# Copies of a transposed group in the order high, low, whole, and layer 1 of a group issued ahead of the transposes two groups on

## The diff under test

In the copies of a group, ScalarE's whole copy now waits for VectorE's subtract, and the subtract no longer waits for the whole copy (the very last group keeps its old order). TensorE frees a bank for the next transposes on the whole copy instead of on the subtract. In every tile but the last, layer 1 of entry n is issued before the transposes of entry n+2, not after them.

```diff
--- before.py
+++ after.py
@@ -271,6 +271,8 @@
             def copy_whole(t, g):
                 if g == 0:
                     wait(act, round_done, (t - 1) * ROUNDS)
+                if not (t == LAST and g == GROUPS - 1):
+                    act.wait_ge(group_low_done, t * GROUPS + g + 1)
                 f0 = g * FEATS
                 nc.scalar.activation(emb[t % 2][:, :, f0:f0 + FEATS].rearrange("p b f -> p f b"),
                                      bank_of(t, g), ACT.Copy).then_inc(group_copied, 1)
@@ -384,7 +386,8 @@
                     for n in range(FEATS * g, FEATS * (g + 1)):
                         weight_low(n)
                 dve.wait_ge(group_high_done, s + 1)
-                dve.wait_ge(group_copied, s + 1)
+                if t == LAST and g == GROUPS - 1:
+                    dve.wait_ge(group_copied, s + 1)
                 nc.vector.tensor_tensor(emb_low[:, s % SPLIT, :, :], bank_of(t, g),
                                         emb_high_f32[:, s % SPLIT, :, :], ALU.subtract).then_inc(group_low_done, 1)
 
@@ -517,7 +520,7 @@
                 if before == "pairs":
                     pe.wait_ge(inter_low_done, before_t)
                 else:
-                    pe.wait_ge(group_low_done, before_t * GROUPS + before + 1)
+                    pe.wait_ge(group_copied, before_t * GROUPS + before + 1)
 
             def transpose_group(t, g):
 
@@ -545,7 +548,7 @@
                 for c in chunks:
                     pe.wait_ge(last_placed, 2 + c)
                     if c == 0:
-                        pe.wait_ge(group_low_done, t * GROUPS + GROUPS - 1)
+                        pe.wait_ge(group_copied, t * GROUPS + GROUPS - 1)
                     nc.tensor.transpose(by_sample(last_pairs_bank[c][0:K_PAIR, :]), chunk_columns(c),
                                         identity[:]).then_inc(pairs_transposed, 1)
 
@@ -627,17 +630,17 @@
                 for n in SEQUENCE:
                     if (t, n) not in ORDER:
                         continue
-                    ahead_t, ahead = ORDER[ORDER.index((t, n)) + 2]
-                    if ahead == "pairs":
-                        transpose_pairs(ahead_t - 1)
-                    else:
-                        transpose_group(ahead_t, ahead)
                     if n == "pairs":
                         if t == 1:
                             pe.wait_ge(w_low_done, len(STAGED))
                         layer1_pairs(t - 1)
                     else:
                         layer1_group(t, n)
+                    ahead_t, ahead = ORDER[ORDER.index((t, n)) + 2]
+                    if ahead == "pairs":
+                        transpose_pairs(ahead_t - 1)
+                    else:
+                        transpose_group(ahead_t, ahead)
                     if n in (0, 1, 2) and t >= 1:
                         pair_products(t - 1, n + 1)
                     if n == 3 and t >= 2:
```

## The program it belongs to

```python
e = jnp.stack([tbl_0[ids[:, 0]], ..., tbl_26[ids[:, 26]]], axis=1)   # (2048, 27, 128), f32
interactions = jnp.einsum('bfd,bgd->bfg', e, e)
z = concatenate([e.reshape(2048, -1), interactions[:, triu_i, triu_j]], axis=1)
h = concatenate([z, dense_ctx], axis=1)           # (2048, 3823)
h = maximum(h @ W_top1 + b_top1, 0.0)             # 512 wide
h = maximum(h @ W_top2 + b_top2, 0.0)             # 256 wide
y = h @ W_top3                                    # (2048, 1)
```

## Baseline

| what | before |
|---|---|
| time, median of 3 runs | 575.24 us |
| time of the profiled execution | 575.17 us |
| its span in the trace | 573.0 us |
| TensorE matmuls busy | 509.3 us (89%) |
| GpSimd busy (432 gathers, mean 956 ns) | 413.3 us (72%) |
| ScalarE, VectorE busy | 245.4, 229.8 us |
| copy to `emb_high`, to `emb`, subtract to `emb_low` | 490, 868, 558 ns each |
| chain of waits: GpSimd gathers, issue, TensorE, DMA | 62%, 20%, 13%, 3% |
| TensorE idle for a gather to land, matmul side | 56.2 us in 44 waits |
| granted TensorE clock | full speed throughout |

### Profiler output for the unedited kernel

The page is one execution under the profiler, slowest core; times in us unless marked ns, Lnnn a source line. Parts: engine busy times, 40 slices in busy tenths (PEclk is TensorE's granted clock), DMA queues, the critical chain, the costliest instruction groups (busy, mean ns, idle before and its releaser), DMA issues.

```text
span 573.0 us, 10576 instructions
## 1 busy us (share of the span) xinstructions
PE 509.3 (89%) x4225; PEld 403.8 (70%) x4225; DVE 229.8 (40%) x476; ACT 245.4 (43%) x486; POOL 413.3 (72%) x436
## 2 busy tenths in 40 slices
PE   0768899999898999989899998989989899998986
PEld 0546677778676877867687786767868687786874
DVE  3663623435253352425335252443426244252535
ACT  3774535343443434434343433434343353432542
POOL 6777777777777777777777777777777777777710
PEclk9999999999999999999999999999999999999999
DMA  8884222222122212222122221222222222222200
GB/s 185 261 247 113 71 54 52 56 52 56 51 57 51 54 53 52 56 52 56 51 54 53 52 56 52 56 53 55 52 52 55 51 57 50 57 52 55 50 18 2
DMA packets 23476, 38.17 MB, mean 67 GB/s; under 512 B 11770, under 2 KB 12682, under 8 KB 23428
## 3 DMA queue, kind: packets, MB, share of 16 engines
q0 software_dynamic: 13824, 28.34, 19.4%
q1 hardware_dynamic: 9604, 9.16, 5.7%
HBM read 37.46 MB, written 0.01 MB: 65 GB/s over the span
## 4 chain that ended last, share of the span: by engine, by line
POOL 62%; issue 20%; PE 13%; DMA 3%; DVE 1%; ACT 0%; DVEq 0%; POOLq 0%
POOL gathered L247 62%; PE p_hid L553 3%; PE p_hid L555 3%; PE p_hid L554 3%; DMA gathered<-tbl_dram,idx 3%; PE p_group L528 1%; PE p_prod L620 1%; DMA idx<-ids_dram 0%; PE p_group L540 0%; PE p_hid_t L585 0%; PE p_hid_t L620 0%; PE p_hid L620 0%; ACT hid L323 0%; ACT emb L275 0%; DVE hid_low L435 0%
## 5 line engine op out<-in xcount | busy, mean ns | idle before, releaser
L247 POOL DMA_INDIRECT gathered<-tbl_dram,idx x432 | 413.1, 956 | 133.7 <-issue 129.8
L388 DVE TENSOR_TENSOR emb_low<-p_group,emb_high 128x384 fp32r<-128x384 f32 x144 | 80.3, 558 | 285.3 <-ACT emb L275 285.2
L268 ACT ACTIVATE emb_high<-p_group 128x384 fp32r<-128x384 f32 x144 | 70.6, 490 | 268.3 <-PE p_group L528 267.9
L553 PE MATMUL p_hid<-w_high,emb_high 128*128 128x512 f32 x432 | 182.9, 423 | 0.0
L554 PE MATMUL p_hid<-w_low,emb_high 128*128 128x512 f32 x432 | 170.6, 395 | 0.0
L555 PE MATMUL p_hid<-w_high,emb_low 128*128 128x512 f32 x432 | 170.5, 395 | 0.0
L528 PE MATMUL p_group<-identity,gathered 128*128 128x128 f32 x432 | 77.2, 288 | 56.5 <-DMA gathered<-tbl_dram,idx 56.2
L275 ACT ACTIVATE emb<-p_group 128x384 f32<-128x384 f32 x144 | 124.9, 868 | 0.0
L528 PEld LDWEIGHTS p_group<-identity,gathered 128*128 128x128 f32 x432 | 48.1, 142 | 83.2 <-DMA gathered<-tbl_dram,idx 67.7
L555 PEld LDWEIGHTS p_hid<-w_high,emb_low 128*128 128x128 f32 x432 | 81.3, 188 | 19.3
L554 PEld LDWEIGHTS p_hid<-w_low,emb_high 128*128 128x128 f32 x432 | 82.0, 190 | 12.9
(11 more groups left out here) (64 smaller groups left out, 262.4 us busy)
## 6 DMA issues: line engine op xcount, KB each, us to landing
w_stage<-w_dense_dram SPq DMA_DIRECT2D x27, 256.0 KB, 3.5
gathered<-tbl_dram,idx POOLq DMA_INDIRECT x432
w_stage<-w_pairs_dram SPq DMA_DIRECT2D x3, 252.0 KB
w_stage<-w_dram SPq DMA_DIRECT2D x2, 256.0 KB, 4.5
ctx_sb<-ctx_rows_dram SPq DMA_DIRECT2D x1, 216.0 KB, 6.8
idx<-ids_dram SPq DMA_DIRECT2D x1, 202.5 KB, 5.8
b_rows<-b_dram SPq DMA_DIRECT2D x1, 128.0 KB, 3.4
w_rows<-w_dram SPq DMA_DIRECT2D x1, 128.0 KB, 4.4
```

Of the source, the lines that this page charges most:

```text
L247: pool.indirect_dma_start(gathered[:, slot, k, :], None, tables[f], bass.IndirectOffsetOnAxis(ap=idx[:, t, f:f + 1], axis=0),).then_inc(gr ...
L268: nc.scalar.activation(emb_high[:, s % SPLIT, :, :], bank_of(t, g), ACT.Copy).then_inc(group_high_done, 1)
L388: nc.vector.tensor_tensor(emb_low[:, s % SPLIT, :, :], bank_of(t, g), emb_high_f32[:, s % SPLIT, :, :], ALU.subtract).then_inc(group_low_d ...
L553: nc.tensor.matmul(dst, high, w_high, start=start, stop=False)
```

## On the chip

The edit hardly moved the run time (+0.37%).

The changed kernel takes 577.49 us (median of 17 runs, 576.01 to 580.12), the kernel before, run beside it, 575.32 us (17 runs, 574.43 to 577.38): ratio 1.0037, 95% interval 1.0024 to 1.0050. It is slower by about 2.2 us, a small loss, but clear of the noise. The profiled execution of the changed kernel took 576.16 us, at the fast end of its own runs, so its trace shows less of the loss than the median does.

The account below looks back on a forecast made before the run. GpSimd's row of gathers was taken to bound the kernel, with the last gather staying near 546.3 us. TensorE's smaller lag at the end gave 575.2 minus about 2: 573.2 us, range 571.8 to 575.3.

Parts of the forecast that it names:

- GpSimd sets the pace: Whole kernel: 432 gathers at 1.25 us each, 540 us, never waiting on TensorE beyond the usual 0.3 us.
- the ring: Six groups between gathers and transposes: slack of some 20 us, so transposes 2 us later cannot hold GpSimd.
- The last gather therefore stays near 546.3 us: End of the gathers: start of the last one unmoved; only TensorE's lag behind the gathers at the end can change.
- The gain on TensorE's side: End of the kernel: TensorE enters the last tile about 2 us earlier, not all lasting; layer 2 gains about 1.9 us.
- both stalls at the end of tile 14: TensorE's 1.19 and 1.02 us at transposes of groups 0 and 1, tile 15; layer 1's 2.1 us block fills them.
- 1.9 us at layer 2 of tile 14: Gain there of about 1.9 us, as the subtract ahead no longer waits for the 0.87 us whole copy.
- The stall at the bank of group 4: Last tile: group 5's transposes wait for the whole copy, ending at about 539.9 us; stall of about 1 us.
- From there on the tail is unchanged: From layer 2 of tile 14 to the end: the tail of 20 us stays as before.
- nothing earned in the earlier tiles counts: Tiles before the end: TensorE still waits for gathers, so time gained there adds nothing.
- The way to a slower time that was named: ScalarE's whole copy behind VectorE blocks later copies, TensorE falls behind gathers: 578.5 us; slower by over 0.5% given 0.06.

## Looking back

### Why the prediction was wrong

It said 573.2 us, 2 us faster; the kernel takes 577.49 us, 2.2 us slower. The main cause: gathers that VectorE's operations held, 1.5 us in all after the first two tiles before the change and 6.1 us after it.

- **That GpSimd sets the pace was right.** 432 gathers, one each 1.25 us, are issued in a row, and they are never held by the ring: the longest gap between two is 0.31 us after the change too.
- **"The last gather therefore stays near 546.3 us" is the step that failed.** It looked only at semaphore waits of GpSimd and took 0.95 us for the gather itself as given. The last gather started at 548.77 us. A gather is held when VectorE runs certain operations over its start, and it then ends 0.82 us after that operation does. In the profiled executions, 6 gathers after the first two tiles were longer than 1.0 us before the change and 23 after it, and that stretch grew by 4.15 us, from 472.67 to 476.82 us. Shown as the main cause: with three VectorE operations (the subtract for `hid1_low`, the copy to `pairs`, the multiply of layer 3) taking a source from PSUM, and the change otherwise kept, the kernel took 571.27 us, 6.2 us less, with no long gather in that stretch (470.75 us). The sign was there before the change: the mean gather took 956 ns, one that nothing holds 945 ns, and 432 times the difference is 4.8 us.
- **The change makes these overlaps by moving VectorE's work against the gathers.** With the new order of the copies alone the kernel took 578.30 us (ratio 1.0050), and 13 gathers were held under the subtract for `hid1_low`, which had moved from 0.13 to 0.31 us after a gather's start to mostly 0.1 to 0.2 us before one. A copy of no use ahead of it, 0.34 us long, brought 573.66 us (ratio 0.9975), below the kernel before. Two such copies (0.93 us) in the kernel before made the same overlaps there, lengthened the same stretch by 3.4 us, and took 582.02 us, of which 3.3 us lie after the last gather. In the full change the holds of that stretch are spread over the subtract (6, 2.3 us), the copy to `pairs` (8, 1.9 us) and the multiply of layer 3 (9, 1.9 us); there the three were taken away together and not one by one.
- **The gain on TensorE's side is there, 1.5 us, but not from where it was forecast.** The forecast had layer 1 ahead of the transposes fill both stalls at the end of tile 14, and then 1.9 us at layer 2 of tile 14, because VectorE's subtract ahead of it no longer waits for the whole copy. Layer 2 of tile 14 started 5.10 us after the start of the last gather instead of 6.63 us. One of the two stalls went, the other was still 0.91 us. With TensorE's order alone layer 2 started 4.85 us after the last gather, with the copies' order alone 7.07 us. So the gain is TensorE's order (1.8 us), and the copies' order gives none: it shortens the stall ahead of layer 2 by 0.8 us, and brings TensorE to the last transposes later by more than that. That 1.5 us is near the 1.9 us forecast is partly luck. The stall at the bank of group 4 came as described, 0.74 us for about 1 us forecast, with the whole copy ending at 542.6 us and the next transposes at 542.73 us. TensorE's order alone took 575.38 us beside 575.87 us for the kernel before, within the interval.
- **"From there on the tail is unchanged" held** (20.0 us before, 574.0 - 553.87 = 20.1 us after).
- **That nothing earned in the earlier tiles counts held for TensorE's waits only.** The first two tiles were 1.7 us shorter after the change, and that counts, since it moves every later gather. It is holds again: they cost 3.3 us there before the change and 1.8 us after it.
- **The way to a slower time that was named is not the one.** It was ScalarE's whole copy behind VectorE making TensorE late, at 578.5 us; that this lies near the measured time is chance. ScalarE does wait 112.7 us in all behind VectorE, and TensorE 12.8 us in 13 waits for VectorE's copies of the pair products, about 1 us in a tile. With the three operations reading PSUM these waits were still 106.4 and 12.4 us, and it was the fastest kernel of all.
- The profiled executions differ by 1.0 us only: the stretch after the first two tiles +4.15 us, the part after the last gather's start -1.44 us, the first two tiles -1.71 us. The median loss of 2.2 us is larger; which of the three makes up the rest in the other executions was not measured.

The Trainium skill, SBUF — State Buffer, section "Who interferes with whom", says that GpSimd shares a pair of SBUF ports with VectorE, that a copy in a two-port mode takes this pair, that an operation with two SBUF inputs contends with a GpSimd instruction that reads SBUF, and that the second to come waits. The rows agree for the gather: two-input subtract, multiply and SBUF copy held it, the same operations with a PSUM source did not. Whether the copy to `pairs` ran in a two-port mode no row shows. They show the reverse too, in a narrow place: 12 times such an operation started 0.01 to 0.04 us before a gather, the gather kept its length, and VectorE's operation took 0.01 to 0.08 us longer than its usual time. Further inside a gather the subtract for `hid1_low` takes 0.68 us as elsewhere.

The same section says of a `tensor_tensor` that it did not stall descriptor generation in an earlier probe. Here the measurement decides: with the copies' order alone, the subtract with two SBUF inputs held eleven gathers by 0.33 to 0.49 us and two by 0.1 us.

### What to carry to other kernels

Where GpSimd issues gathers back to back and sets the pace, read the durations of single gathers and not only its waits: a gather that is 0.2 to 0.5 us longer now and then has no releaser in any row, and no semaphore in the program says why. Before an order is judged, take VectorE's copies and two-input operations whose tensor inputs all lie in SBUF off the gathers' path (a PSUM source where there is one; another engine was not tried here); otherwise the result of any reordering depends on where these operations land against the gathers' starts, and 0.34 us of place was worth 0.75% here (ratios 1.0050 and 0.9975).

### What was not expected of the hardware

- The hold depends on who starts first, sharply: started 0.12 us before the gather, the copy to `pairs` held it until 0.81 us after its own end; started 0.08 us after, it cost nothing. The turn lies near 0.04 us before the gather's start: of 13 operations that started later than 0.045 us before it, 12 held nothing. The subtract for `emb_low`, which has one PSUM input, held none: in the kernel before it ran from 261.06 us over the gather at 261.34 us, which took 0.94 us.
- The copy to `pairs` meets the gather a second time, about 0.5 us into it, and the subtracts and the multiply do not. In the six traces of kernels that compute the same outputs, 12 gathers in which this copy started 0.36 to 0.51 us after their own start ended 0.09 to 0.11 us after the copy did and so took 0.96 to 1.12 us; in seven in which it started at 0.51 to 0.57 us the gather kept 0.94 to 0.95 us and the copy took 0.55 to 0.62 us instead of 0.49 us. A stream transpose ran over the start of all these gathers, but it is not the cause, as two places in the kernel with TensorE's order alone show, with the transpose at the same 0.09 us before the gather:

```profile
308.61 0.57 DVE L403 STREAM_TRANSPOSE products<-prod 128x416 f32<-128x416 f32 x1
308.70 0.94 POOL L247 DMA_INDIRECT gathered<-tbl_dram,idx  x1 [0.30 <-PE p_group L528]
309.21 0.61 DVE L406 COPY pairs<-products 128x351 f32<-128x351 f32 x1
...
511.89 0.57 DVE L403 STREAM_TRANSPOSE products<-prod 128x416 f32<-128x416 f32 x1
511.98 1.11 POOL L247 DMA_INDIRECT gathered<-tbl_dram,idx  x1 [0.30 <-PE p_group L528]
512.49 0.51 DVE L406 COPY pairs<-products 128x351 f32<-128x351 f32 x1
```

- The copy to `pairs` takes 0.49 us for 351 columns from SBUF and 0.53 us from PSUM. It is hardly faster from SBUF, and yet only that form holds gathers.
- The long gathers of the first two tiles lie under the subtract for `w1_low`, and the four kernels with the new order of the copies reached the 55th gather at 71.4 to 72.6 us, the four with the old one at 73.7 to 75.7 us. So this order gains some 2.7 us there while it loses more later. Holds make up the whole difference: they cost 1.1 to 2.4 us there with the new order and 3.3 to 5.3 us with the old one, and the time of the 55th gather less its holds is 70.1 to 70.4 us in all eight. Why the new order leaves fewer of them was not taken apart.
- In the kernel before with the subtract for `hid1_low` moved 0.93 us later, after a stretch of 4 us in which TensorE was busy for 1.48 us, its granted clock was 0.65 over the next 2 us, a mean of time at 1.2 and at 2.4 GHz, and the 64 pair product matmuls there took 3.50 us instead of 2.08 us at full clock in the kernel before.
